# Third layer: GpSimd adds the two parts of the turned queries and keys, and VectorE works through a product in another order

### What is the reference?

```python
def l2norm(t):
    return t / jnp.clip(jnp.linalg.norm(t, axis=-1, keepdims=True), 1e-12)

def rotate_half(x):
    x1, x2 = jnp.split(x, 2, axis=-1)
    return jnp.concatenate([-x2, x1], axis=-1)
...
q = l2norm(q) * qs
k = l2norm(k) * ksc
...
q = q * cos * scale + rotate_half(q) * sin * scale
k = k * cos / scale + rotate_half(k) * sin / scale
```

### Which lines change?

GpSimd adds `rot` to `qk_raw` before it takes the power, and signals the sum with a new semaphore. On VectorE the addition and its wait are gone; the reduction comes first, then the cosine part, then the two sine parts, and the bank is released with the last of them (it was released with the cosine part, which came third, ahead of the reduction). The two `rot` buffers are now taken in the order of all eight items, and VectorE waits, ahead of the sine parts, until GpSimd has added the item two before.

```diff
+        sum_ready = [sem(f"sum_ready{l}") for l in range(DEPTH)]
...
+        order_qk = [x for t in range(STEPS) for x in BESIDE[t] if x[0] == "qk"]
+
+        def turned_taken(eng, rd, item):
+
+            k = order_qk.index(item) - 2
+            while k >= -2 * len(order_qk):
+                _, l, i = before = order_qk[k % len(order_qk)]
+                n = batch(rd, stream(before)) + k // len(order_qk)
+                if 0 <= n < B:
+                    eng.wait_ge(sum_ready[l], n * 4 + i + 1)
+                    return
+                k -= 2
...
                             pool.wait_ge(ss_ready[l], n * 4 + i + 1)
+                            whole = qk_raw[:, i, :]
+                            pool.tensor_tensor(whole, whole, rot[:, order_qk.index(item) % 2, :], ALU.add).then_inc(sum_ready[l], 1)
                             pool.tensor_tensor(rinv[:, i, :], ssm[:, i, :], g.neg_half[:, 0:LH], ALU.pow).then_inc(rinv_ready[l], 1)
                             pool.wait_ge(rinv_ready[l], n * 4 + i + 1)
+                            pool.wait_ge(sum_ready[l], n * 4 + i + 1)
...
-                        chain["qk", l] = Chain(dve, qk_chain[l], batch(rd, of), 3 * 4)
+                        chain["qk", l] = Chain(dve, qk_chain[l], batch(rd, of), 4)
...
-                        rh = rot[:, i % 2, :].rearrange("p (h d) -> p h d", h=LH)
+                        rh = rot[:, order_qk.index(item) % 2, :].rearrange("p (h d) -> p h d", h=LH)
...
+                        m = ch.mark(dve.reduce_sum(ss[:, i, :], sq[:, i % 2, :].rearrange("p (h d) -> p h d", h=LH), AX.X))
+                        dve.tensor_tensor(qk_raw[:, i, :].rearrange("p (h d) -> p h d", h=LH), bh, table(cos, 0, LD), ALU.mult)
+                        turned_taken(dve, rd, item)
                         dve.tensor_tensor(rh[:, :, 0:LHALF], bh[:, :, LHALF:LD], table(sin, 0, LHALF), ALU.mult)
-                        m = ch.mark(dve.tensor_tensor(rh[:, :, LHALF:LD], bh[:, :, 0:LHALF], table(sin, LHALF, LD), ALU.mult))
-                        G.took(dve.tensor_tensor(qk_raw[:, i, :].rearrange("p (h d) -> p h d", h=LH), bh, table(cos, 0, LD),
-                                                 ALU.mult), rd, item)
-                        ch.mark(dve.reduce_sum(ss[:, i, :], sq[:, i % 2, :].rearrange("p (h d) -> p h d", h=LH), AX.X))
+                        G.took(dve.tensor_tensor(rh[:, :, LHALF:LD], bh[:, :, 0:LHALF], table(sin, LHALF, LD), ALU.mult), rd, item)
                         ch.wait(m)
-                        G.wait_taken(dve, rd, item)
-                        ch(dve.tensor_tensor(qk_raw[:, i, :], qk_raw[:, i, :], rot[:, i % 2, :], ALU.add))
                         dve.tensor_scalar(ssm[:, i, :], ss[:, i, :], 1e-24, None, ALU.max).then_inc(ss_ready[l], 1)
```

### Where does the old version spend its time?

The page is one execution under the profiler, slowest core; times in us unless marked ns, Lnnn a source line. Parts: engine busy times, 40 slices in busy tenths (PEclk is TensorE's granted clock), DMA queues, the critical chain, the costliest instruction groups (busy, mean ns, idle before and its releaser), DMA issues. The chain is left out here.

```text
span 2804.7 us, 76487 instructions
## 1 busy us (share of the span) xinstructions
PE 2430.8 (87%) x30232; PEld 1818.7 (65%) x30232; DVE 2011.0 (72%) x5914; ACT 1680.5 (60%) x3663; POOL 791.0 (28%) x820
## 2 busy tenths in 40 slices
PE   6858899997889999999999999999997669999964
PEld 6745677775556666566666666666655548999943
DVE  5556544444678777877788777877784599999988
ACT  3334555553465556555555556555653498999997
POOL 3325200002233232313232233322231172111167
PEclk9959999997999999999999999999997698999987
DMA  6101355552000000000000000000000015666511
GB/s 214 39 13 42 103 158 152 156 157 89 11 17 14 5 17 18 15 4 17 17 17 4 16 17 17 15 4 13 14 13 7 1 51 171 204 195 201 186 43 51
DMA packets 104304, 175.16 MB, mean 62 GB/s; under 512 B 16272, under 2 KB 73744, under 8 KB 103824
## 3 DMA queue, kind: packets, MB, share of 16 engines
q1 hardware_dynamic: 94608, 153.20, 18.3%
q0 software_dynamic: 8192, 16.79, 2.1%
q10 hardware_dynamic: 1152, 0.27, 0.0%
HBM read 130.50 MB, written 26.74 MB: 56 GB/s over the span
## 5 line engine op out<-in xcount | busy, mean ns | idle before, releaser
L2015 POOL TENSOR_TENSOR l_rinv<-l_ssm,w_neg_half 128x8 f32<-128x8 f32 x128 | 210.4, 1644 | 562.7 <-DVE l_ssm L2312 562.6
L257 PE MATMUL bank<-l_kT,l_qT 32*128 32x128 f32 (+1 forms) x3072 | 356.3, 351 | 8.4 <-DVE l_qm L1382 6.9
L2046 ACT ACTIVATE l_probsT<-bank 128x768 f32<-128x768 f32 x256 | 208.1, 813 | 248.8 <-PE bank L257 248.6
L257 PE MATMUL bank<-l_qm,l_kT 32*128 32x128 f32 (+1 forms) x3072 | 352.7, 348 | 0.0
L276 DVE TENSOR_REDUCE l_tops<-bank 128x2 f32<-128x256 f32 (+1 forms) x384 | 196.0, 510 | 123.1 <-PE bank L257 120.6
L2724 DVE RECIPROCAL l_rden<-l_den 128x256 f32<-128x256 f32 x128 | 223.9, 1749 | 28.9 <-ACT l_den L2635 28.3
L893 POOL DMA_INDIRECT back<-sorted_y,pos x128 | 125.5, 980 | 381.6 <-DMA sorted_y<-l_y_tile 350.7
L277 DVE TENSOR_REDUCE l_tops<-bank 128x2 f32<-128x512 f32 (+1 forms) x384 | 227.6, 593 | 0.0
L257 PEld LDWEIGHTS bank<-l_kT,l_qT 32*128 32x128 f32 x3072 | 206.8, 191 | 17.0 <-DVE l_qm L1382 9.3
L2181 DVE TENSOR_REDUCE l_negmax<-bank 128x4 f32<-128x512 f32 x128 | 88.4, 691 | 163.9 <-PE bank L1778 163.4
L257 PEld LDWEIGHTS bank<-l_qm,l_kT 32*128 32x128 f32 x3072 | 204.5, 189 | 0.1
(11 more groups left out here) (354 smaller groups left out, 6833.8 us busy)
## 6 DMA issues: line engine op xcount, KB each, us to landing
l_expert<-in_experts SPq DMA_DIRECT2D x72, 768.0 KB, 4.2
l_expert<-in_experts SPq DMA_DIRECT2D x72, 578.0 KB, 3.6
l_x_tile<-sorted_x SPq DMA_DIRECT2D x144, 64.0 KB, 4.1
sorted_y<-l_y_tile SPq DMA_DIRECT2D x144, 64.0 KB, 3.7
l_v_half<-l_v SPq DMA_DIRECT2D x32, 264.0 KB, 3.2
sorted_x<-x_all SPq DMA_DIRECT2D x18, 256.0 KB, 4.1
l_v_half<-l_v SPq DMA_DIRECT2D x32, 132.0 KB, 3.1
l_x<-in_x SPq DMA_DIRECT2D x8, 256.0 KB, 5.3
```

Of the source, the lines that this page charges most:

```text
L257: lasts.append(pe.matmul(bank[:, at:at + n * P], lhs[:, c * P:(c + 1) * P], rhs[:, x0 * P:(x0 + n) * P], start=False, stop=(i == 1), skip_ ...
L2015: pool.tensor_tensor(rinv[:, i, :], ssm[:, i, :], g.neg_half[:, 0:LH], ALU.pow).then_inc(rinv_ready[l], 1)
L2046: Bt.took(act.activation(probsT[:, (j // 2) % 2, 2 * (j % 2):2 * (j % 2) + 2, :], two[:, :, 0:AW], ACT.Exp), rd, use)
```

### How long did it take before?

| | |
|---|---|
| time, median of 3 runs | 2804.96 us (2803.25 to 2809.34) |
| the profiled execution's own time | 2806.52 us |
| its span in the trace | 2804.7 us |
| mean granted TensorE clock | 0.95 |
| TensorE (PE) busy | 2430.8 us, 87% |
| VectorE (DVE) busy | 2011.0 us, 72% |
| ScalarE (ACT) busy | 1680.5 us, 60% |
| GpSimd (POOL) busy | 791.0 us, 28% |

### What happened to the run time?

The edit hardly moved the run time (+0.21%).

| | before | changed |
|---|---|---|
| median | 2804.8 us (30 runs) | 2809.93 us (29 runs) |
| profiled execution, own time | 2806.52 us | 2814.85 us |
| its span | 2804.7 us | 2813.1 us |
| VectorE busy | 2011.0 us | 1948.7 us |
| GpSimd busy | 791.0 us | 947.1 us |

The ratio is 1.0021, 95% interval 1.0015 to 1.0028: slower by 0.21%, about 6 us. VectorE lost 128 operations and 62 us of work; the kernel got nothing for it. The profiled execution of the changed kernel was one of its longer ones, 5 us above its median.

What follows compares the result with a forecast made beforehand. The prediction took TensorE, held up by VectorE in the third layer, as the bound: about 2 us a batch less waiting for VectorE, 1 us more for banks, net 1 us on 16 batches, 15 us: 2790 us, range 2768 to 2812.

Steps and rivals of the forecast that it cites:

- TensorE sets the pace and is held up by VectorE: Third layer: TensorE busy 461 of 500 us, VectorE 380; TensorE's waits for VectorE about 4 us a batch.
- saves up to 3.6 us a round that can matter: VectorE's eight additions a batch, about 0.6 us each; six lie where it runs without a gap.
- 2 us of it come through: Third layer: TensorE waits about 2 us a batch less for VectorE.
- The bank is released 0.6 us later and TensorE waits there, 1 us a round: Release after VectorE's fourth operation instead of third; almost no slack at transposes and v projection, about 1 us a batch more waiting.
- GpSimd adds in 1.05 us, its queue doesn't grow much: Sum on GpSimd priced by its scaling's row; 0.8 to 1.6 us free between products takes it up.
- scaled queries come 0.4 us later, mostly unneeded: GpSimd's scaled queries come about 0.4 us later through its addition, and are mostly not needed then.
- The strongest way to the other side, 2816 us, by late releases alone: Release costs 0.6 us at three or four places a batch, maxima gain less: 0.7 us a batch lost; slower overall 0.22.
- The range: 2768 to 2812 us; faster by over 0.2% 0.57, within 0.2% 0.21, slower 0.22.
- The likeliest value, 2790: Whole kernel: net 1 us a batch saved on 16 batches, 15 us, giving 2790 us.

### Why was the prediction wrong?

The main cause of the measured 6 us: GpSimd's addition, which the forecast put at nothing, costs 1.8 us a round, and the later bank release 1.5, more together than the 2.9 us that taking the addition off VectorE saves. Per round of the third layer, 16 of them: 90.93 us before, 88.03 with no addition at all, 89.49 with no addition in the new order with its late release, 91.28 with the addition on GpSimd. The sum is +0.35 us, 5.6 us in all. With the addition left out the changed kernel took 2778.3 us against 2806.4 us of the kernel before, with it 0.21% more than that kernel: 35 us for 1.27 us of work, eight times a round (29 of them are the 1.8 us of 16 rounds).

- *TensorE sets the pace and is held up by VectorE, which saves up to 3.6 us a round that can matter; 2 us of it come through.* Right in kind, low: 2.9 us. With no addition at all and VectorE's old order, TensorE's waits of over 0.1 us fell from 6.6 to 4.5 us in a round: the longest one for the maxima from 0.85 to 0.25 us, those for `x_all` (0.54 us) and for ScalarE's `l_probs` (0.47 us) to nothing. The other 0.8 us of the 2.9 show in no such wait.
- *The bank is released 0.6 us later and TensorE waits there, 1 us a round.* Right in kind, low by a third: 1.5 us a round with no addition, 1.7 us with VectorE's own addition (the order changed alone took 2833.1 us against 2806.4). Four lines of TensorE show the waits, 23.8 us between 900 and 2100 us, the largest of them at two projections of queries and keys that the forecast had not looked at (0.47 and 0.57 us a time).
- *GpSimd adds in 1.05 us, its queue doesn't grow much, and scaled queries come 0.4 us later, mostly unneeded.* This is the step that failed, and by it the sign: the sum had no term for GpSimd's addition, and it cost 1.8 us a round. The addition took 1.27 us, not 1.05; the kernel before had that price in its own trace, in two additions over 128x512 that GpSimd does in another layer (L512 and L519, 1.27 us each on average). The forecast compared GpSimd's idle 0.8 to 1.6 us with the addition and asked whether the queue would grow; it didn't ask when each scaled product is needed. Lined up from the start of a round, GpSimd could begin on the third of three products in a row 0.35 us earlier than before. (VectorE began its last operation on it, the clipping `ssm`, 0.64 us earlier, but that took 0.46 us where it takes 0.16, and ended just as GpSimd finished scaling the second product.) The addition then held the product 1.23 us, and it came out 0.88 us later, not 0.4. In the kernel before it was scaled at 1504.72 us, and TensorE needed it at about 1505.1: 0.4 us of slack, and TensorE itself now arrived 0.35 us earlier. So TensorE stood 0.76 us there (10.5 us in 14 such waits between 900 and 2100 us), where the kernel before had no wait. At 21 us into the round, behind that product, 0.85 of the 1.8 us were lost.
- *What was not seen at all:* most of the other 0.95 us. Some of VectorE's operations stood still while GpSimd ran one over 512 columns. The addition into `x_all` took 1.13 us in place of 0.34 behind GpSimd's scaling, which the longer chain had moved there, and TensorE was 0.48 us later behind it. The normalisation of `xn` directly behind a product took 1.54 us in place of 0.59, once a round, and about 0.3 us of it reached TensorE. With GpSimd's addition replaced by a power over 5 columns, 0.1 us shorter, the normalisation was back at 0.59 and the one into `x_all` was not; a round took 90.66 us, 1.2 us more than with no addition and 0.6 less than with it. Of those 0.6 us, 0.28 were lost by the third product already, so they are length, and 0.3 where the normalisation stands.
- *The strongest way to the other side, 2816 us, by late releases alone.* Putting VectorE's old order back, with GpSimd still adding, took those waits away and left the kernel at 1.0004 of the time before; the release alone isn't why there was no gain. In the old order GpSimd's addition costs 3.0 us a round (90.99 against 88.03), in the new one 1.8: the two costs overlap. At the third product the addition cost 1.4 us in the old order and 0.85 in the new one, where the bank had already made TensorE 0.4 us later.
- *The range* held the time (2809.9 in 2768 to 2812) near its end, and by luck: saving less release was 1.4 us a round where the forecast had 1, and the 1.8 us for GpSimd were in no term. The likeliest value, 2790, was 20 us low.

What stays open: these places within a round are read from single rounds of the traces; no run removed VectorE's stall behind the scaling alone. Nor was the change tried with a scaling that needs no power, or with the three products spread over more steps. Of the 35 us, some 6 lie outside the 16 times 1.8; in the profiled executions the changed kernel lost 11.4 us to the one without the addition ahead of the first full round, at a granted clock of 0.94 against 0.98, and why the clock was lower there was not tested.

### What carries over to other kernels?

Idle time on the helper engine is not slack: before work is moved there, follow each result from the relieved engine through the longer chain to the place where it is needed, the last of several in a row above all, and reckon that the consumer will arrive earlier by whatever the move saves. When an edit also moves the operation that releases a shared bank, price the two parts apart; here they were +1.5 and +1.8 us a round against -2.9 us, and any two of the three would have given a wrong sign or size. Look also at what the relieved engine does in SBUF while the helper runs its large operations, the old ones that the longer chain moves as well as the new one. And take the new operation's price from a row with the same inputs: the scaling's 1.04 us was not the addition's 1.27.

### What did the runs show of the hardware?

- The same addition over 128x512 fp32 took 1.27 us on GpSimd and 0.68 us on VectorE, 1.9 times as long; GpSimd's scaling, whose second input is 8 columns spread over 512, took 1.04 us. The Trainium skill, GPSIMD Engine Reference, section "4.1 Engine selection", calls elementwise operations with two inputs about twice as slow on GpSimd; the trace agrees.
- Some VectorE operations stand while GpSimd works on 512 columns: two normalisations took 1.54 us beside the addition and 0.59 without it, an addition of two operands in SBUF 1.13 us beside the scaling and 0.34 without it. The kernel before had this too: once a round an addition into `x_all` took 1.15 us beside the scaling, in the changed kernel 0.42. Others did not: operations that read PSUM (the maxima, the sine and cosine parts) kept their 0.41 and 0.68 us, and the reduction of the squares, from SBUF to SBUF over 512 columns, kept 0.67 to 0.69 us beside the scaling. The Trainium skill, SBUF — State Buffer, section "Terms", says that VectorE and GpSimd share a pair of ports that is locked for a full instruction and that the other one blocks; for the operations that stood the trace agrees.
- GpSimd's powers over 5 and 8 columns, which lasted 1.17 and 1.64 us, did not hold these normalisations up at all (0.59 and 0.60 us beside them). Read as "any GpSimd operation, for its full length", the rule is too wide here. Whether the amount of data or the kind of operation makes the difference, no run shows, since the two changed together.
- A power on GpSimd took 0.70, 1.17 and 1.64 us for 2, 5 and 8 columns, so nearly 0.16 us a column with some 0.4 us fixed; by an addition's 1.27 us for 512 columns it is much the dearest operation of this chain for its size.
